# Expert units in two tables, the first run beside the last batch's output work, with five PSUM banks and rows transposed one unit ahead

## What was changed

There are two tables. The first is computed while the last batch's attention runs, from the counts of batches 0 to 5, and lists 17 units with 256 rows each; the second is computed in units 11 and 12 and lists the 22 others, which begin where the first ones ended in each expert. The output work, norm, router and placing of batch 7, and the placing of batch 6, stand between the parts of units 0 to 12. The expert phase uses one bank for transposed rows (before: two), two for hidden values (before: four) and two for results. Rows are transposed one unit ahead (before: two).

```diff
+EARLY = B - 2
+NFULL = -(-(EARLY * T * 2 - NE * (UR - 1)) // UR)
-TABLE_STEPS = 21
+TABLE_STEPS = (25, 27)
-        BANK_X, BANK_H, BANK_Y = 0, 2, 6
+        BANK_X, BANK_H, BANK_Y = 0, 2, (1, BANK_O)
 # queue of loads and stores (sync engine)
-            load_w1(0)
-            for i in range(NUNIT):
-                ... load_rows(i), then load_w1(i + 1)
+            store_table(0)
+            load_table(0)
+            sp.wait_ge(table_ready[0], 16)
+            sp.wait_ge(scattered, 16 * (2 * NT * EARLY + 1))
+            sp.wait_ge(low_ready, 4 * B)
+            sp.wait_ge(mv_full, MV["X1", B - 1] + 1)
+            for i in range(NSLOT):
+                load_rows(i)
+            sp.wait_ge(st_full, ST_UNITS * NG * B)
+            sp.wait_ge(s_full, S_UNITS * NG * B)
+            for i in range(3):
+                load_w1(i)
+            sp.wait_ge(mv_done, MV["J1", B - 1] + 1)
+            sp.dma_start(out_v[B - 1], x_res[:, (B - 1) % 2, :, :]).then_inc(x1_stored[(B - 1) % 2], 16)
+            for i in range(3, NUNIT):
+                if i == 13:
+                    sp.wait_ge(table_step, TABLE_STEPS[0] + 5)
+                if 13 <= i < 17:
+                    write_pad(2 * (i - 13))
+                    write_pad(2 * (i - 13) + 1)
+                if i == 15:
+                    store_table(1)
+                if i == 16:
+                    load_table(1)
+                if i == NFULL:
+                    sp.wait_ge(table_ready[1], 16)
+                load_w1(i)
+                if i == NFULL:
+                    sp.wait_ge(scattered, 16 * (2 * NT * B + 1))
+                    sp.wait_ge(pads_written, 16 * NE)
+                if i >= NSLOT:
+                    load_rows(i)
 # TensorE
-                wait(pe, eT_ready, i - 1)
+                wait(pe, eT_ready, i)
...
-                        wait(pe, gelu_done, 2 * (i - 2) + f // 2 + 1)
+                    wait(pe, gelu_done, 2 * (i - 1) + f // 2 + 1)
...
-            rows_transposes(0)
-            rows_transposes(1)
+            for piece in range(len(VALUES_LAYOUT)):
+                weighted_values(last, 3, piece)
+                if piece == 1:
+                    o_transposes(last, 2)
+            ...
+            rows_transposes(0)
             for i in range(NUNIT):
-                up(i)
-                if i + 2 < NUNIT:
-                    rows_transposes(i + 2)
+                for f in range(KF):
+                    up(i, f)
+                    if i == 0 and f == 0:
+                        o_transposes(last, 3)
+                    if i == 0 and f > 1:
+                        attn_transposes(last, f - 2)
+                    if i == 6 and f % 2:
+                        y_transposes(last, f // 2)
+                if i + 1 < NUNIT:
+                    rows_transposes(i + 1)
+                if i == 0:
+                    ranks(last - 1)
+                    project(last, 0)
+                    project(last, 1)
                 if i:
                     down(i - 1)
+                if i == 6:
+                    router(last)
+                if i == 9:
+                    ranks(last)
 # VectorE, in the loop over units: placing of batch 6 (i 0, 1), norm of batch 7 (i 2 to 5),
 # route (i 7, 8), place (i 10, 11), second table (i 11, 12), in steps between a unit's parts
+                if i in (2, 3, 4, 5):
+                    go_on(ln2, 1)
                 ...
 # GpSimd
+            scatter(B - 2, range(2 * NT))
...
             for i in range(NUNIT):
+                if i == NFULL:
+                    pool.wait_ge(table_ready[1], 16)
+                    for q in range(2):
+                        pool.wait_ge(x1_stored[q], 16 * (B // 2 + 1))
...
+                if 9 <= i < 13:
+                    scatter(B - 1, (2 * (i - 9), 2 * (i - 9) + 1))
```

More of the change, by code:

```diff
@@ L75, in mv_order @@
         yield i, 0
-    for b in range(-1, B + 2):
+    for b in range(-1, B + 1):
         core, post, nxt, ahead, late = flags(b)
@@ L82, in mv_order @@
             yield "QK3", b + 1
-        if late:
+        if late and b < B:
             yield "K", b - 2
@@ L88, in mv_order @@
             yield "A3", b - 1
+            if b == B:
+                yield "K", b - 2
             yield "J0", b - 1
@@ L104, in mv_order @@
             yield "R", b - 1
+    yield "K", B - 1
 def ma_order():
@@ L221, in block_kernel @@
         cnt = sb("cnt", [P, NE])
+        ended = sb("ended", [P, NE])
+        used = sb("used", [P, NE])
+        used_more = sb("used_more", [P, NE])
         cnt_i = sb("cnt_i", [P, NE], I32)
@@ L225, in block_kernel @@
         tiles_end = sb("tiles_end", [P, NE])
-        passed = sb("passed", [P, 2, NE])
-        tab = sb("tab", [P, 7])
-        tab_i = sb("tab_i", [P, TAB], I32)
+        passed = sb("passed", [P, 3, NE])
+        tab = sb("tab", [P, 9])
+        tab_i = sb("tab_i", [P, 2, TAB], I32)
         past_i = sb("past_i", [P, 2], I32)
@@ L310, in block_kernel @@
         scattered = sem("scattered")
-        counted = sem("counted")
         table_step = sem("table_step")
-        parity_made = sem("parity_made")
         pads_written = sem("pads_written")
-        table_stored, table_ready = sem("table_stored"), sem("table_ready")
+        table_stored = [sem(f"table_stored{i}") for i in range(2)]
+        table_ready = [sem(f"table_ready{i}") for i in range(2)]
         w2_loaded = [sem(f"w2_loaded{i}") for i in range(NE // 2)]
@@ L417, in _, with store_table, load_table, write_pad @@
                 sp.dma_start(out[TOK + q * P:TOK + (q + 1) * P, :], pad[:, q, 0:D]).then_inc(x1_stored[q], 16)
-            for b in range(-1, B + 1):
+            for b in range(-1, B):
                 body(b)
-            sp.wait_ge(table_step, 5)
-            for e in range(NE):
+            def store_table(which):
+                rows = (slice(0, NFULL), slice(NFULL, NUNIT))[which]
+                sp.wait_ge(table_step, sum(TABLE_STEPS[:which + 1]))
+                sp.dma_start(tab_d[rows, :], tab_i[0:rows.stop - rows.start, which, :]).then_inc(table_stored[which], 16)
+            def load_table(which):
+                rows = (slice(0, NFULL), slice(NFULL, NUNIT))[which]
+                sp.wait_ge(table_stored[which], 16)
+                sp.dma_start(tab_row[:, TAB * rows.start:TAB * rows.stop],
+                             tab_d[rows, :].rearrange("(o i) c -> o (i c)", o=1)).then_inc(table_ready[which], 16)
+            def write_pad(e):
                 end = sp.value_load(pad_i[0:1, e:e + 1], min_val=e * CAP, max_val=e * CAP + TOK)
@@ L605, in ranks @@
                 pe.matmul(o, before_bf[:, :], both[:, :, :].rearrange("p t e -> p (t e)"), start=True, stop=False)
-                pe.matmul(o, ones_bf[:, :], count[:, 0:NT, :].rearrange("p t e -> p (t e)"),
-                          start=False, stop=True).then_inc(mv_full, 1)
+                mm = pe.matmul(o, ones_bf[:, :], count[:, 0:NT, :].rearrange("p t e -> p (t e)"), start=False, stop=True)
+                if n in (EARLY - 1, B - 1):
+                    mm = pe.matmul(mv("K", n)[:, NT * NE:(NT + 1) * NE], ones_bf[:, :], count[:, NT, :], start=True, stop=True)
+                mm.then_inc(mv_full, 1)
             def body(b):
@@ L685, in _ @@
                 body(b)
-            pe.wait_ge(mv_done, MV["K", B - 1] + 1)
-            pe.matmul(ps[:, BANK_MA, 0:NE], ones_bf[:, :], count[:, NT, :], start=True, stop=True).then_inc(counted, 1)
             def rows_transposes(i):
                 pe.wait_ge(rows_loaded[i % NSLOT], 16 * (i // NSLOT + 1))
-                wait(pe, eT_ready, i - 1)
+                wait(pe, eT_ready, i)
                 for k in range(KD):
                     for r in range(UT):
-                        mm = pe.transpose(ps[:, BANK_X + i % 2, (UT * k + r) * P:(UT * k + r + 1) * P],
+                        mm = pe.transpose(ps[:, BANK_X, (UT * k + r) * P:(UT * k + r + 1) * P],
@@ L699, in rows_transposes, with up @@
                                           rows_sb[:, i % NSLOT, r, k * P:(k + 1) * P], ident[:, :])
                 mm.then_inc(eT_full, 1)
-            def up(i):
-                pe.wait_ge(w1_split, i + 1)
-                pe.wait_ge(eT_ready, i + 1)
-                terms = [(w, a, k) for k in range(KD) for w, a in ((w1_hi, eT_hi), (w1_hi, eT_lo), (w1_lo, eT_hi))]
-                for f in range(KF):
-                    if f % 2 == 0:
-                        wait(pe, gelu_done, 2 * (i - 2) + f // 2 + 1)
[L710 to L714, removed]
+            def up(i, f):
+                if f == 0:
+                    pe.wait_ge(w1_split, i + 1)
+                    pe.wait_ge(eT_ready, i + 1)
+                if f % 2 == 0:
+                    wait(pe, gelu_done, 2 * (i - 1) + f // 2 + 1)
+                terms = [(w, a, k) for k in range(KD) for w, a in ((w1_hi, eT_hi), (w1_hi, eT_lo), (w1_lo, eT_hi))]
+                o = ps[:, BANK_H + f // 2, (f % 2) * UR:(f % 2 + 1) * UR]
```

(230 more changed lines are left out.)

46 lines of the change are left out of this document (15 added, 31 removed).

## The program it belongs to

```python
# L0_attn: 16 heads of 16, causal
x = x + attention(layernorm(x))            # (8, 512, 256)
# L0_ffn: 8 experts, 2 for each token
tokens = layernorm(x).reshape(-1, 256)
logits = tokens @ router_w.T
topk_vals, topk_idx = top_k(logits, 2)
weights = softmax(topk_vals)
h = gelu(tokens @ w1[e])                   # w1 (8, 256, 512), exact gelu
out_e = h @ w2[e]                          # w2 (8, 512, 256)
x = x + sum(weights * out_e[topk_idx])
```

## The kernel as it stood

| | |
|---|---|
| time, median of 3 runs | 916.96 us (910.89 to 923.42) |
| the profiled execution, its own time | 919.01 us |
| its span | 917.1 us |
| its mean granted clock | 0.931 |
| last transposed scores end | 535.9 us |
| first unit's up matmuls start | 606.96 us |
| last unit's down matmuls end | 900.86 us |
| units | 39 |

### Its profile

One profiled execution on the slowest core, in us unless ns is written; L12 is line 12 of the kernel. 1 busy time (PEld: TensorE's weight loads), 2 busy tenths in 40 slices (PEclk: granted clock), 3 DMA queues, 4 the chain that ended last, 5 costly groups with the idle time before them and its releaser, 6 DMA issues.

```text
span 917.1 us, 17313 instructions
## 1 busy us (share of the span) xinstructions
PE 759.0 (83%) x6173; PEld 536.9 (59%) x6173; DVE 567.2 (62%) x1511; ACT 442.5 (48%) x764; POOL 364.5 (40%) x523
## 2 busy tenths in 40 slices
PE   3388989989989999999999956159888898889893
PEld 2145545546555555555455433158878888878883
DVE  5377766787778678877677582345545555545551
ACT  3025655655656556556546621054455555544541
POOL 4713332353362353443533732304444444444444
PEclk9678999999999999999999985579999999999997
DMA  4848587185473772762656201455666666666653
GB/s 121 179 60 177 72 144 134 52 158 117 87 171 68 137 165 59 140 129 64 137 103 208 72 12 58 139 173 127 137 132 145 140 139 139 139 132 129 137 99 35
DMA packets 99675, 109.31 MB, mean 119 GB/s; under 512 B 10951, under 2 KB 87240, under 8 KB 99592
## 3 DMA queue, kind: packets, MB, share of 16 engines
q1 hardware_dynamic: 85176, 89.26, 44.0%
q0 software_dynamic: 14416, 18.95, 12.2%
HBM read 69.69 MB, written 38.10 MB: 118 GB/s over the span
## 4 chain that ended last, share of the span: by engine, by line
PE 35%; DVE 22%; DMA 22%; issue 8%; ACT 7%; SPq 3%; POOL 2%; POOLq 1%; DVEq 0%; ACTq 0%
DMA out_rows<-y_sb,rows_sb 12%; DVE mx L997 7%; PE ps L505 5%; DMA rows_sb<-rows_d 5%; PE ps L543 4%; PE ps L581 4%; PE ps L484 3%; PE ps L528 3%; PE ps L724 3%; DMA stacks<-parts_d 3%; ACT probs L777 2%; PE ps L507 2%; PE ps L712 2%; DVE stats L923 2%; SPq L358 2%
## 5 line engine op out<-in xcount | busy, mean ns | idle before, releaser
L997 DVE TENSOR_REDUCE mx<-ps 128x1 f32<-128x512 f32 (+3 forms) x352 | 222.5, 636 | 115.2 <-PE ps L507 114.3
L777 ACT ACTIVATE probs<-ps 128x512 f32<-128x512 f32 x320 | 188.0, 598 | 185.8 <-PE ps L528 182.8
L1383 POOL TENSOR_SCALAR_AFFINE_SELECT probs<-probs 128x256 f32<-128x256 f32 (+1 forms) x320 | 119.3, 379 | 240.0 <-ACT probs L777 238.8
L1472 POOL DMA_INDIRECT out_rows<-y_sb,rows_sb x78 | 123.5, 1583 | 197.0 <-DVE y_sb L1311 169.7
L505 PE MATMUL ps<-stacks 96*128 96x256 bf16 (+3 forms) x512 | 143.1, 315 | 33.8 <-DMA stacks<-parts_d 17.6
L528 PE MATMUL ps<-stacks 99*128 99x512 bf16 (+3 forms) x512 | 123.2, 303 | 2.9 <-ACT probs L777 2.8
L543 PE MATMUL ps<-probs,v_aug 128*32 128x256 f32 (+1 forms) x1536 | 110.4, 361 | 0.1
L505 PEld LDWEIGHTS ps<-stacks 96*128 96x128 bf16 x512 | 50.6, 100 | 97.1 <-DVE mx L997 51.2
L507 PE MATMUL ps<-mask_bf,ident_bf 128*128 128x128 bf16 x512 | 103.0, 226 | 0.0
L724 PE MATMUL ps<-w_hi,hT_hi 128*128 x312 | 93.8, 301 | 8.8 <-issue 8.1
L877 ACT ACTIVATE stacks<-ps 128x512 f32<-128x512 f32 x78 | 46.6, 598 | 112.4 <-PE ps L712 112.4
(11 more groups left out here) (158 smaller groups left out, 1438.1 us busy)
## 6 DMA issues: line engine op xcount, KB each, us to landing
stacks<-parts_d SPq DMA_DIRECT2D x192, 128.0 KB, 5.8
stacks<-in_L_ffn_w SPq DMA_DIRECT2D x39, 512.0 KB, 4.4
parts_d<-parts SPq DMA_DIRECT2D x32, 384.0 KB, 4.3
rows_sb<-rows_d SPq DMA_DIRECT2D x39, 258.0 KB, 2.8
x_in<-in_L_attn_x SPq DMA_DIRECT2D x8, 512.0 KB, 9.5
x_res<-in_L_attn_x SPq DMA_DIRECT2D x8, 512.0 KB, 5.8
out_rows<-x_res SPq DMA_DIRECT2D x8, 512.0 KB, 4.4
stacks<-in_L_ffn_w SPq DMA_DIRECT2D x4, 1024.0 KB, 10.3
```

The source lines that it names most:

```text
L777: act.activation(probs[:, g % 2, u, :], ps[:, BANK_ST + u % 2, :], ACT.Exp, scale=SCALE).then_inc(exp_done, 1)
L997: dve.tensor_reduce(mx[:, i, h:h + per], bank.rearrange("p (h k) -> p h k", h=per), AX, ALU.max).then_inc(max_taken, 1)
L1383: pool.affine_select(out=view, in_=view, compare_op=ALU.is_ge, fill=0.0, base=0, pattern=pattern, channel_multiplier=-1).then_inc(masked, 1)
L1472: pool.indirect_dma_start(out, bass.IndirectOffsetOnAxis(ap=rows_sb[:, i % NSLOT, r, D + 1:D + 2].bitcast(U32), axis=0), y_sb[:, i % NSLOT ...
```

## Timing with the edit

Faster: a run takes 8.7% less time than it did.

The changed kernel takes 835.57 us (median of 4 runs, 832.75 to 839.83), the kernel before in the same comparison 914.78 us: ratio 0.9126, 95% interval 0.9046 to 0.9207. It is faster by 79 us, outside the range of the prediction on the fast side. In the comparisons of the experiments the kernel before has medians of 916.42 and 919.3 us; one of the seven runs behind the second was a slow one (927.25 us), which its ratio leaves out.

A forecast was written before the change was run, and what follows sets the result against it. The prediction took a serial chain before the first unit and the row-slot loop in the units as the bounds. It summed 547 + 265 for units + 19 output work + 14 stalls + 16 tail = 861, predicting 862 us, 846 to 884.

The forecast's parts named there:

- a loop through the row slots: Expert units before the change: an add's landing through load, transposes and down matmuls to a later add, 7.55 us a unit.
- output work that stood alone: Before the first unit: the last output work would fill TensorE time between units, not be removed; about 17 us.
- the link behind the transposes: In the row-slot loop, the down matmuls were taken to follow transposes issued two units ahead, before the add.
- the price of a unit: Expert units after the change: TensorE binds at 2.87 + 2.84 + 0.67, 6.4 us; with gaps 6.8, times 39 is 265.
- The 0.67 us for transposes: Part of the 6.4 us of TensorE work predicted for each expert unit.
- The start: First unit after last scores at 535.9 us: loads about 6, split halves 2.3, waits 3, so about 547.
- The output work: Last output work placed between units: about 17 us and nearly 2 more from before 550, 19 in the sum.
- The stalls: Expert phase, 14 us: scatters ahead of unit 0's adds, second table's stores and pads holding w1 loads, more expert starts.
- The third, more first units of experts: Stall cause: nearly twice as many expert starts, each waiting for the previous unit's adds, about 7.4 us from result to landing.
- The prediction's way to 941 us: Expert units: adds serialise, about 9.2 us a unit, 547 + 359 + 35 is 941 us; slower was given 0.02.
- The tail: Kernel's end: 16 us from the last matmul's end to the end, read before the change as 900.9 to 917.
- The five PSUM banks: Expert phase: five banks instead of eight would cost little, as GELU of a half ends during transposes and down matmuls.

## Review

### Why the prediction missed, and what the time went into

The forecast was 862 us with a range of 846 to 884; the kernel took 835.6. The direction was right, and so were the two mechanisms, a loop through the row slots that sets the pace of the units (256 rows of one expert each) and output work that stood alone before them; the size was not. Of 79 us, about 49 come from the pace of the units and about 30 from the overlap of the last batch's output work. In separate runs, the kernel before with the transposes moved one ahead and nothing else took 867.3 us (49 less than its 916.4), and the changed kernel with the loop slowed down again, by four row slots in place of five, took 884.4 (32 less than 916.4). The overlap by itself was not run.

**The main cause.** Before, TensorE waited for rows in most units, 21 of some 26 between 660 and 860 us: the landing of an add frees a slot, rows are loaded into it, transposed, split, and only behind them in the engines' order came the result of a unit three earlier, whose add frees the next slot. One turn took 15.1 us and covered two units, 7.55 us each. Of the 1.38 us above the 6.17 of the kernel after about 0.9 are idle time (TensorE was busy for 88.28 us of 700 to 800), and the rest are stages that take longer behind a wait: 0.66 us in place of 0.44 for the transposes, 3.10 in place of 2.85 for the down matmuls. Transposed one ahead, a turn of the same length would cover three units, 5 us each, and TensorE's own work binds at 6.17. The prediction had the down matmuls as the link behind the transposes; in the trace it was the splits of rows and w1 on ScalarE and VectorE, which changes nothing in the count of units. That it was a wait for rows and not TensorE's order is shown from the other side: with six slots and each unit's rows issued ahead of its w1, transposes still two ahead, the kernel before took 865.2 us, at 6.20 us a unit (919.3 without these two edits).

**The step that failed is the price of a unit.** The prediction took 6.4 us of TensorE work and "with gaps I take 6.8", 39 x 6.8 = 265 us. Measured: 6.17, 39 x 6.17 = 241 us, or 24.6 us less. That is more than the 23 us between the predicted sum of 861 and the 838.0 us of the profiled execution; the other terms nearly cancel. Two things were mis-sized. The 0.67 us for transposes was read in a unit that had just waited for rows; following other matmuls without a wait they add 0.44. They then last 0.60 us from first start to last end (725.24 to 725.84), of which the first 0.17 lie beside the end of the stage before. And no gaps exist once nothing waits: from 700 to 822 us TensorE was busy for 121.33 of 122.00. The gaps of before were the loop's own waits, which the change takes away; the allowance counted them again.

**The start** was put at 547 us and came at 550.74, 4 us late. The last split of w2 on VectorE ended at 545.3; the routing of batch 6 and the split of w1 stood behind it.

**The output work** was priced at 19 us from a stretch where the granted clock was 0.50 and 0.59. Between units it takes about 10, with a granted clock of 0.95 from 551 to 583 us and 0.96 from 592 to 645: two sets of output transposes 0.85 and 1.08, the projection 5.15, transposes for the router 0.88, the router 1.69 (its 16 matmuls took 3.60 in the stretch of before at the low clock). 9 us less.

**The stalls** were put at 14 us. From the first unit's matmuls to the point where the chain leaves TensorE (822.14) the stage took 271.4 us; less 241 for units and 10 for output work, 21 remain, 7 more than forecast. About 14.5 are idle time, and the rest is work at the lower clock, in unit 0 and behind the two long waits. Two of the named causes are those waits: the scatters ahead of unit 0's add (7.2 us idle), and pads ahead of a w1 load (5.7 us), where the queue also stood waiting for the counts of these pads on VectorE, which the prediction did not name. The third, more first units of experts, cost nearly nothing. GpSimd did wait more for earlier adds than before the change (15.6 us in 4 waits), 58.0 us in 18 waits after 560 us:

```profile
POOL out_rows L1654 <- DMA out_rows<-y_sb,rows_sb: 58.0, 18, 5.6
```

but the kernel before with the transposes one ahead and its single table, so with no more first units than before, has nearly the same, 53.3 us in 21 waits. So these waits came with the faster pace: an add also waits for the add two units earlier. And between 700 and 822 us only 0.7 us of TensorE's time was idle: the loop has 15.1 us of latency for three units of 6.17, so 3.4 us of slack by this estimate to absorb such waits. The prediction's way to 941 us, a wait for all earlier adds in each unit at 9.2 us a unit, didn't occur; how the 9.2 was worked out it did not say, and no run shows it.

**The tail**, 16 us, measured 15.9. Both run from where the chain leaves TensorE (900.86 before, 822.14 after); the last matmuls end at 902.3 and 823.5, so what the prediction called the last matmul's end was not that, with no effect on the sum.

The sum of the profiled execution (span 838.0): 550.7 + 240.6 + 10 + 20.8 + 15.9, against 547 + 265 + 19 + 14 + 16. The five PSUM banks cost nothing that shows in the pace: the eight-bank kernel with the transposes one ahead runs at 6.15 us a unit, this one at 6.17. Single causes of the 21 us were read from the trace and not taken away in a run.

### What to carry to other kernels

- Where slots, transfers and engines form a loop, divide the latency of one turn by the number of units that it covers, and compare with the busiest engine's time for a unit. Working less far ahead can lengthen the span of the loop: what is done early also needs its buffer early, and in a fixed order it holds up what stands behind it.
- A unit's price for a state without waits has to be read where nothing waits before it, and the idle time that a change removes must not be added again as an allowance for gaps.
- An added buffer helps only up to the next wait: look at what the refilling load stands behind in its queue.

### What the runs showed of the hardware

- One stage's time depends on what TensorE did just before. Four transposes add 0.44 us after other matmuls, and take 0.66 after a short wait at full clock (granted 1.00), and 1.09 to 1.12 after a long one. A down stage took 4.44 us behind 7.2 us of idle time and 2.85 otherwise; the granted clock of 583 to 592 us was 0.83 in the mean, a mix of the levels 1.2 and 2.4 GHz.
- In unit matmuls of 256 columns one starts every 0.12 us at full clock (24 in 2.88 us). The Trainium skill, page "TensorE: Matmul & The Clock Gate", section "Wait — 56ns, not 53.3ns?", gives columns divided by 2.4 GHz plus about 2.5 ns, by which an estimate for 256 columns is 109 ns; the measured 120 ns decides here. Weight loads were busy for 120.89 of 122 us beside them, which may be the reason; no run tested it.
- Rows, w1 loads and adds together moved 157 GB/s from 700 to 822 us, where the same traffic at the slower pace had moved 127 to 145 in most slices of before, without the loads growing slower on the whole: 4.5 against 4.4 us for a w1, 3.0 against 2.8 for the rows, in the median.
